# GpSimd's norms and value-bias additions between the operations of its weight splits; the overflow blocks as a chain of conditions, with the last sums signalled per bank

**Trace summary.** One profiled execution on the slowest core, in us unless ns is written; L12 is line 12 of the kernel. 1 busy time (PEld: TensorE's weight loads), 2 busy tenths in 40 slices (PEclk: granted clock), 3 DMA queues, 4 the chain that ended last, 5 costly groups with the idle time before them and its releaser, 6 DMA issues.

```text
span 266.4 us, 7262 instructions
## 1 busy us (share of the span) xinstructions
PE 225.5 (85%) x2889; PEld 187.9 (71%) x2889; DVE 163.8 (61%) x344; ACT 131.5 (49%) x299; POOL 128.4 (48%) x98
## 2 busy tenths in 40 slices
PE   1899999999999399774993689999999998897580
PEld 1657767887787287763583578999999987786450
DVE  2966747776867232487588989858866644624312
ACT  1426866768577015553483286469674433332200
POOL 2796299968599991013010826994996000000000
PEclk9999999999999655995797569999999999999977
DMA  6839504432314224000005041584500000000002
GB/s 218 213 93 358 191 4 159 144 91 88 101 61 158 78 84 157 2 4 1 0 2 160 0 160 33 154 291 160 159 2 4 2 0 2 2 2 2 7 5 81
DMA packets 18168, 22.87 MB, mean 86 GB/s; under 512 B 3449, under 2 KB 15825, under 8 KB 18129
## 3 DMA queue, kind: packets, MB, share of 16 engines
q1 hardware_dynamic: 18130, 22.33, 25.9%
HBM read 21.79 MB, written 0.52 MB: 84 GB/s over the span
## 4 chain that ended last, share of the span: by engine, by line
PE 49%; POOL 20%; DVE 13%; issue 8%; ACT 6%; DMA 1%; PEld 0%; PEldq 0%; DVEq 0%; ACTq 0%; POOLq 0%
PE ps L897 14%; PE ps L914 12%; POOL wp L490 8%; POOL stage L488 4%; PE ps L761 4%; POOL wp L486 4%; PE ps L862 3%; PE ps L940 3%; PE ps L649 2%; PE ps L638 2%; POOL hp L490 2%; DVE we L1487 2%; DMA xs<-in_x_dram 1%; PE ps L684 1%; PE ps L586 1%
## 5 line engine op out<-in xcount | busy, mean ns | idle before, releaser
L490 POOL TENSOR_TENSOR wp<-stage,wp 128x2048 f16<-128x2048 f32 x13 | 54.9, 4222 | 1.1
L897 PE MATMUL ps<-xg,wp 128*128 128x128 f16 x576 | 40.8, 223 | 3.7 <-ACT xg L1144 2.0
L1155 ACT ACTIVATE ps<-ps,biasT 128x128 f32<-128x128 f32 x96 | 26.7, 341 | 29.3 <-PE ps L897 29.3
L897 PEld LDWEIGHTS ps<-xg,wp 128*128 128x128 f16 (+1 forms) x576 | 36.7, 100 | 5.7 <-issue 4.3
L914 PE MATMUL ps<-wp,hp 128*128 128x256 f16 (+1 forms) x288 | 37.8, 281 | 3.2 <-issue 3.0
L488 POOL TENSOR_SCALAR stage<-stage 128x2048 f32<-128x2048 f32 x14 | 27.8, 1983 | 25.2 <-ACT wp L1008 19.8
L1465 DVE CAST hp<-ps 128x512 f16<-128x512 f32 x24 | 16.5, 689 | 26.7 <-ACT ps L1155 26.6
L914 PEld LDWEIGHTS ps<-wp,hp 128*128 128x128 f16 x288 | 27.3, 100 | 7.8 <-issue 4.0
L1022 ACT ACTIVATE prob<-ps,nmax 128x256 f32<-128x256 f32 x64 | 25.1, 477 | 6.7 <-DVE nmax L1253 6.4
L1253 DVE TENSOR_REDUCE nmax<-ps 128x4 f32<-128x1024 f32 x16 | 19.5, 1222 | 11.3 <-PE ps L614 11.2
L667 PE MATMUL ps<-ident,prob 128*128 128x128 f32 x128 | 18.3, 285 | 4.6 <-DVE pT L1286 4.6
(11 more groups left out here) (192 smaller groups left out, 425.6 us busy)
## 6 DMA issues: line engine op xcount, KB each, us to landing
stage<-in_L_ffn_w_dram SPq DMA_DIRECT2D x16, 1024.0 KB, 5.4
ctx_ring<-in_ctx_dram SPq DMA_DIRECT2D x4, 512.0 KB, 5.1
stage<-in_L_ffn_rw_dram SPq DMA_DIRECT2D x1, 1024.0 KB, 7.9
xs<-in_x_dram SPq DMA_DIRECT2D x1, 512.0 KB, 3.8
out_dram<-xn SPq DMA_DIRECT2D x4, 128.0 KB, 1.8
wraw<-in_L_xattn_q_w_dram SPq DMA_DIRECT2D x1, 256.0 KB, 4.1
wraw<-in_L_xattn_k_w_dram SPq DMA_DIRECT2D x1, 256.0 KB, 4.3
wraw<-in_L_xattn_v_w_dram SPq DMA_DIRECT2D x1, 256.0 KB, 4.5
```

What stands on the lines that cost most here:

```text
L490: pool.tensor_tensor(lo, w, hi, ALU.subtract).then_inc(split_lo_p, 1)
L897: m = pe.matmul(ps[:, 2 + half, i * P:(i + 1) * P], weights(expert(b), wl, dc * HID + hc * P, P), xg[:, b % 2, xl, dc, :], start=(n == 0), ...
L1155: m = act.activation(piece, piece, ACT.Silu, bias=bias, scale=1 / WSCALE)
```

**Timings so far.**

| what | value |
|---|---|
| time, median of 3 runs (range) | 269.14 us (268.12 to 269.16) |
| the profiled execution: its time, its span | 268.11 us, 266.4 us |
| TensorE, VectorE, ScalarE, GpSimd busy | 85%, 61%, 49%, 48% of the span |
| granted TensorE clock, 74 to 83 us | 1.00; TensorE busy 9.00 of 9.00 us |
| granted TensorE clock, 83 to 92 us | 0.84; TensorE busy 4.38 of 9.00 us |
| granted TensorE clock, 92 to 101 us | 0.50; TensorE busy 8.31 of 9.00 us |
| granted TensorE clock, 101 to 126 us | 0.77 |
| granted TensorE clock, 205 to 252.2 us | 1.00 |
| granted TensorE clock, 252.2 to 259.2 us | 0.76 |
| the 24 output products of a block, in the chain that ended last | 2.62 us in blocks 0 to 6, 4.47 us in block 11 |

**Task.**

```python
x = x + xattn(layernorm(x), ctx_1024, mask)      # 16 heads
x = x + attn(layernorm(x))                       # 8 heads, low-rank q, k, v with biases
logits = silu(x @ rw1 + rb1) @ rw2 + rb2         # the x from here on is layernorm(x)
k_logits, k_index = top_k(logits, 2); k_prob = softmax(k_logits)
for e in range(8):
    we = sum(where(k_index == e, k_prob, 0))
    out = out + we[:, None] * (silu(x @ w1[e] + b1[e]) @ w2[e] + b2[e])
x = x + out
```

**Patch.** On GpSimd, a split is cut into its three operations, and each norm with its value-bias addition now stands between two of them instead of behind one or two whole splits. The wait for `m_done` and the one for the query parts come sooner in its program. In the expert stage, TensorE, ScalarE and VectorE no longer ask for each of the 15 possible blocks whether it is used: blocks 0 to 6 run as a plain loop, and from block 7 on each level of a nested chain asks once whether there is one block more. Its other side finishes the last two blocks. TensorE's last sums signal once for each PSUM bank, without a drain, and VectorE's closing additions wait for one bank each.

```diff
             split(1)
             split(2)
+            pool.wait_ge(m_done, 1)
+            high(3)
             norm_scale(1, 0)
             add_value_bias(0)
-            pool.wait_ge(m_done, 1)
-            split(3)
+            scale(3)
+            low(3)
+            pool.wait_ge(qbd_ready, 1)
+            pool.wait_ge(qbd_hi_ready, 1)
+            high(4)
+            scale(4)
             norm_scale(1, 1)
             add_value_bias(1)
-            pool.wait_ge(qbd_ready, 1)
-            pool.wait_ge(qbd_hi_ready, 1)
-            split(4)
-            split(5)
+            low(4)
+            high(5)
+            scale(5)
             norm_scale(1, 2)
             add_value_bias(2)
-            split(6)
+            low(5)
+            high(6)
+            scale(6)
             norm_scale(1, 3)
             add_value_bias(3)
+            low(6)
...
+                    if last and t % 2:
+                        m.then_inc(all_summed, 1)
+                if not last:
+                    m.then_inc(sum_done, 1)
...
-            for b in range(NBLK):
-                with used(b - 1):
-                    with used(b):
...
-                            with pe.If(extras > b + 1 - E):
-                                if b + 2 < NBLK:
-                                    with used(b + 2):
-                                        load_expert(b + 2)
-                                        gather_and_turn(b + 2)
-                                load_expert(b + 1)
-                                load_expert(b)
-                                hidden_around_output(b)
-                            with pe.Else():
-                                load_expert(b)
-                                output(b)
...
-            pe.drain().then_inc(all_summed, 1)
+            for b in range(E - 1):
+                load_expert(b + 2)
+                with used(b + 2):
+                    gather_and_turn(b + 2)
+                hidden(b + 1)
+                output(b)
+                if b == 0:
+                    start_sums()
+                if b:
+                    combine(b - 1)
+
+            def close(b):
+
+                output(b)
+                combine(b - 1)
+                combine(b, last=True)
+
+            def chain(b):
+
+                if b + 2 < NBLK:
+                    with pe.If(extras > b + 2 - E):
+                        load_expert(b + 2)
+                        gather_and_turn(b + 2)
+                        hidden_around_output(b)
                         combine(b - 1)
+                        chain(b + 1)
+                    with pe.Else():
+                        hidden_around_output(b)
+                        combine(b - 1)
+                        close(b + 1)
+                else:
+                    hidden_around_output(b)
+                    combine(b - 1)
+                    close(b + 1)
+
+            with pe.If(extras > 0):
+                chain(E - 1)
+            with pe.Else():
+                close(E - 1)
...
-            dve.wait_ge(all_summed, 1)
             for t in range(NT):
+                dve.wait_ge(all_summed, t // 2 + 1)
```

More of the change, by code:

```diff
@@ L479, in _, with high, scale, low @@
             small_context(3)
-            def split(k):
+            def high(k):
+                pool.wait_ge(in_stage[k % STAGE], 16 * (k // STAGE + 1))
+                pool.tensor_scalar(parts(k)[0], stage[:, k % STAGE, :], WSCALE, 1.0, ALU.mult,
+                                   ALU.mult).then_inc(split_hi_p, 1)
+            def scale(k):
                 w = stage[:, k % STAGE, :]
[L483 to L486, removed]
                 wait_high_part(pool, k)
                 pool.tensor_scalar(w, w, WSCALE, 1.0, ALU.mult, ALU.mult).then_inc(chunk_scaled, 1)
+            def low(k):
+                hi, lo = parts(k)
                 pool.wait_ge(chunk_scaled, LOW_BY_POOL.index(k) + 1)
-                pool.tensor_tensor(lo, w, hi, ALU.subtract).then_inc(split_lo_p, 1)
+                pool.tensor_tensor(lo, stage[:, k % STAGE, :], hi, ALU.subtract).then_inc(split_lo_p, 1)
+            def split(k):
+                if k in HIGH_BY_POOL:
+                    high(k)
+                scale(k)
+                low(k)
             def add_value_bias(t):
@@ L933, in hidden_around_output, with combine @@
                         hidden_chunk(b + 1, hc)
-            def combine(b):
+            def combine(b, last=False):
                 pe.wait_ge(y_pair, b + 1)
@@ L942, in combine @@
                                       skip_group_check=True)
-                m.then_inc(sum_done, 1)
+                    if last and t % 2:
+                        m.then_inc(all_summed, 1)
+                if not last:
+                    m.then_inc(sum_done, 1)
             gather(0)
@@ L964, in _ @@
             extras = pe.value_load(owner[0:1, EXTRA:], min_val=0, max_val=EXTRA)
-            for b in range(NBLK):
-                with used(b - 1):
-                    with used(b):
-                        if b + 1 < E:
-                            with used(b + 2):
-                                load_expert(b + 2)
-                                gather_and_turn(b + 2)
-                            hidden(b + 1)
-                            output(b)
-                        elif b + 1 < NBLK:
-                            with pe.If(extras > b + 1 - E):
-                                if b + 2 < NBLK:
-                                    with used(b + 2):
-                                        load_expert(b + 2)
-                                        gather_and_turn(b + 2)
-                                load_expert(b + 1)
-                                load_expert(b)
-                                hidden_around_output(b)
-                            with pe.Else():
-                                load_expert(b)
[L985 to L991, removed]
-                        combine(b - 1)
@@ L993, in _ @@
-            with used(NBLK - 1):
-                combine(NBLK - 1)
-            pe.drain().then_inc(all_summed, 1)
+            for b in range(E - 1):
[12 more added lines that the diff above has]
+                combine(b, last=True)
@@ L1172, in _, with chain @@
             extras = act.value_load(owner[0:1, EXTRA:], min_val=0, max_val=EXTRA)
[L1173 to L1183, removed]
+            for b in range(E - 1):
+                with used(b + 2):
+                    gathered(b + 2)
+                hidden(b + 1)
+                if b == 0:
+                    split(11)
+                if b == 1:
+                    split(12)
+                if b == 2:
+                    split(13)
+                if b == 3:
+                    split(15)
+                if b == 4:
+                    split(16)
+                output(b)
                 if b == 2:
                     split(14)
+            def chain(b):
+                if b + 2 < NBLK:
+                    with act.If(extras > b + 2 - E):
+                        gathered(b + 2)
+                        hidden(b + 1)
+                        output(b)
+                        chain(b + 1)
+                    with act.Else():
+                        hidden(b + 1)
+                        output(b)
+                        output(b + 1)
+                else:
+                    hidden(b + 1)
+                    output(b)
+                    output(b + 1)
+            with act.If(extras > 0):
+                chain(E - 1)
+            with act.Else():
+                output(E - 1)
         @block.vector
@@ L1508, in _ @@
             extras = dve.value_load(owner[0:1, EXTRA:], min_val=0, max_val=EXTRA)
[L1509 to L1520, removed]
+            for b in range(E - 1):
+                with used(b + 2):
+                    with used(b + 3):
+                        one_hot(b + 3)
+                    turned(b + 2)
+                hidden(b + 1)
+                output(b)
                 if b == 0:
@@ L1524, in _, with chain @@
                     split(13)
-            dve.wait_ge(all_summed, 1)
+            def chain(b):
+                if b + 2 < NBLK:
+                    with dve.If(extras > b + 2 - E):
+                        if b + 3 < NBLK:
+                            with used(b + 3):
+                                one_hot(b + 3)
+                        turned(b + 2)
+                        hidden(b + 1)
+                        output(b)
+                        chain(b + 1)
+                    with dve.Else():
+                        hidden(b + 1)
+                        output(b)
+                        output(b + 1)
+                else:
+                    hidden(b + 1)
+                    output(b)
+                    output(b + 1)
+            with dve.If(extras > 0):
+                chain(E - 1)
+            with dve.Else():
+                output(E - 1)
             for t in range(NT):
+                dve.wait_ge(all_summed, t // 2 + 1)
```

**Effect.** Run time went down by 4.2%.

The changed kernel takes 257.66 us (median of 4 runs, 256.86 to 259.35) against 269.15 us before: 0.958 of it, 95% interval 0.951 to 0.964. Page of the changed kernel: the span, TensorE's busy time with its share and instructions, and the granted clock in 40 slices.

The account below looks back on a forecast made before the run. It took two places to bound the path: VectorE's wait for GpSimd at the end of cross attention, and the tail. Gains of 6.0 + 4.7, or 10.7 us, gave 258.4 us against 269.15, range 254 to 262.5.

Parts of the forecast that it names:

- first step: End of cross attention: GpSimd is free for the third norm before its variance is there, taking 5.5 us off the path.
- tail: Second place on the path, from the overflow blocks to the closing additions: forecast to gain 4.7 us in all.
- The fourth norm may hold VectorE: End of cross attention: VectorE may wait for this norm until about 94 us; charged only 0.5 us.
- A clock that falls later: End of cross attention: TensorE's granted clock falls later, which should give back 1 us.
- whole first part: End of cross attention: all its terms together, forecast to gain 6.0 us.
- The gap before block 11's output products: Tail: the 1.52 us gap of branches and register loads after their last operand goes away, gaining 1.4 us.
- Two register loads less in each overflow block: Tail, blocks 9 and 10: each loses two register loads, gaining 1.4 us by their gaps.
- One jump takes back 0.5 us: Tail: one jump to the other side of the chain takes back about 0.5 us of the register loads' gain.
- The closing additions come 1.5 of 3.1 us sooner: Tail: failed conditions and a drain take 3.1 us; 1.5 counted, as VectorE must jump out of four nested levels.
- The clock stays up for block 11's output products: Tail: after a shorter pause the 24 products take 2.62 instead of 4.46 us; at even odds, 0.9 us.
- The rival forecast: Wait returns in self attention behind the fourth norm, jumps cost TensorE 2.8 us each: about 271 us; chance of slower 0.02.

**Why the prediction came out right, with its first step wrong and its tail mis-sized.**

The time was forecast as 258.4 us and came out as 257.66, so direction and sum held. The main cause of the gain is GpSimd's order: alone it takes the kernel from 268.68 to 261.16 us. The chain and its signals alone take it to 263.71.

- *The third norm's wait of 5.5 us comes off the path, because GpSimd is free for it sooner.* This step failed. With only the third norm moved ahead, VectorE's wait of 5.52 us vanished and the kernel took 268.26 us, as before (268.67): VectorE waited 8.77 us at the fourth norm instead. The bound was not the place of one norm but all that GpSimd had to do ahead of the fourth, behind which self attention begins. In the kernel before, GpSimd worked on the splits from 32.91 us on, with pauses of 6.9 us in all at the first three norms, and reached the fourth at 99.73. Moving only the fourth norm ahead of the low part before it brought nothing either (268.94 against 269.02), because the stop at the third then held TensorE's scores. Both moves gave 265.34 us. The rest of the new order, in which high parts fill GpSimd's waits for the first two norms, gave the last 4.2 us; in the trace it brings the start of self attention 2.0 us nearer, and the rest goes along with a higher clock. The prediction did not count those at all.
- *The fourth norm may hold VectorE, a charge of 0.5 us.* In the changed kernel VectorE waits 2.64 us for it, and TensorE's scores for the first tile had ended at 94.23, 0.8 us before VectorE could take them up. The charge was near; that this norm is the gate of the stage was missed.
- *A clock that falls later gives back 1 us.* The clock did fall later: it is 1.00 instead of 0.50 from 92 to 101 us. What that is worth was not measured by itself; with only the third norm moved it was 0.86 there, and the time was that of before. The whole first part was forecast at 6.0 us and is 6.4 in the trace where the overflow blocks begin.
- *The gap before block 11's output products, 1.4 us.* They started 1.52 us after their last operand before and 0.34 after: 1.2 us.
- *Two register loads less in each overflow block, 1.4 us.* Mis-sized: from the start of block 8's hidden products to that of block 10's it took 18.98 us before and takes 15.92 now, 3.1 us less. The two pauses of 0.98 us ahead of the hidden products of blocks 9 and 10 are gone; which part of the rest is due to the register loads was not measured.
- *One jump takes back 0.5 us.* Mis-sized by far. TensorE stands 2.50 and 1.28 us at it, and the products behind it run at a granted clock of 0.69. With the jump removed, and with it the program for blocks that these inputs do not need, the kernel took 251.50 us, 6.2 us less. With a jump over one level instead of four it took 252.99.
- *The closing additions come 1.5 of 3.1 us sooner, for VectorE has to leave four nested levels.* Mis-sized the other way: they started 4.13 us after the last sums began and now start 0.65 after, 3.5 us less, and VectorE's way out of the levels shows nowhere, as it was waiting for TensorE (0.71 us).
- *The clock stays up for block 11's output products, 0.9 us at even odds.* It stayed up: 2.78 us instead of 4.46.
- *Left out.* From block 10's hidden products to the sums of block 9 it took 14.97 us before, 18.95 in the changed kernel and 12.81 without the jump. So the chain wins 2.2 us there, which the sum did not have, and the jump costs 6.1.

So the total was met by luck in the tail: gains that were put too low or left out (registers 1.7, closing additions 2.0, clock 0.8 and the chain's 2.2 us) cancelled a jump that was put too low by more than 5 us. The rival forecast, a stage end that gives the wait back behind the fourth norm and jumps of 2.8 us each, about 271 us, named both mechanisms. The first was averted by the fourth norm's own move. The second came once, and cost more: TensorE stood still for 3.78 us in two gaps, and a lower clock followed. The 2.8 us were no price of a jump, either: before, TensorE stood 2.82 us ahead of block 11's output products, but their last operand came 1.3 us after that pause began.

**What to carry to other kernels.**

When an engine that works in order on background jobs also serves the path, its whole queue up to the last of those services can be the bound: taking away the largest wait in the trace here only moved it to the next service. So look at when the engine reaches the last one; in the kernel before that was 99.73 us, with VectorE waiting 1.88 us for it. A run with a single move tells whether the wait comes back. And in a chain of conditions look at the exit that every execution takes: what the jump cost here is not the comparison, for met conditions left no gap, but the standing still behind it and the clock that fell with it.

**What the runs showed of the hardware.**

- A jump of TensorE to the other side of a condition cost 2.24 us over one level of code and 2.50 plus 1.28 us over four, against no gap without it. In three kernels with such a jump TensorE went on 1.67 to 1.69 us after the end of a packet of 16 KB on an instruction queue. The Trainium skill, page "Runtime: NRT & Kernel Launch", section "Instruction fetch mechanics", states that instructions come in blocks of 16 KiB and that "A taken branch whose target isn't in the current 2-page window forces a DMA fetch of the target page before execution can continue". The packets' size agrees with it, and the first gap fits it; the gaps give the price here. The second gap is open.
- The same pause costs twice, the second time through the clock: after the 2.50 and 1.28 us the granted clock was 0.69 in the mean from 231 to 242 us, where block 11's hidden products run, and 0.50, the level of 1.2 GHz, from 235 to 240.5. After the 2.24 us of the jump over one level it was 0.55 from 232.2 to 236 us. Before the change a pause of 2.82 us stood ahead of block 11's output products, the clock was 0.76 in the mean from 252.2 to 259.2 us, and they took 4.46 us instead of 2.78. A pause of 1.65 us at the same place in the changed kernel left the clock at 1.00.
- In the kernel without the jump the closing additions start at 243.58 us and the span ends at 250.3, 6.7 us later, against 4.2 us in the changed kernel. No instruction of the kernel stands there in the trace, but SyncE waits for the output to land in memory, 3.6 us without the jump and 1.4 in the changed kernel:

```profile
SPq L70 <- DMA out_dram<-xn: 3.6, 1, 3.6
```

That is 2.2 of the 2.5 us; why the output landed later is open. So in that execution the jump's absence saved more time ahead of the closing additions than the span shows.
